# The sum transfers of chunk 0 stand ahead of the gathers of chunk 5 on GpSimd

**Profile.** One profiled execution on the slowest core, in us unless ns is written; L12 is line 12 of the kernel. 1 busy time (PEld: TensorE's weight loads), 2 busy tenths in 40 slices (PEclk: granted clock), 3 DMA queues, 4 the chain that ended last, 5 costly groups with the idle time before them and its releaser, 6 DMA issues.

```text
span 2225.3 us, 93025 instructions
## 1 busy us (share of the span) xinstructions
PE 2192.2 (99%) x41204; PEld 1299.5 (58%) x41204; DVE 2094.1 (94%) x1923; ACT 1838.1 (83%) x2637; POOL 1208.2 (54%) x664
## 2 busy tenths in 40 slices
PE   8699999999999999999999999999999999999998
PEld 5355556555565555556555555655556555555654
DVE  7589999999999999999999999999999999999984
ACT  7488888888888888888888888888888888888882
POOL 8655655556465555655655465664655555575100
PEclk9899999999999999999999999999999999999999
DMA  5334334353443443344353443434344343433333
GB/s 176 80 72 97 80 86 102 81 111 77 98 96 73 99 95 92 80 95 101 72 114 87 89 93 82 102 85 103 81 92 96 82 100 85 100 81 84 81 71 94
DMA packets 160540, 203.81 MB, mean 92 GB/s; under 512 B 81780, under 2 KB 82436, under 8 KB 159492
## 3 DMA queue, kind: packets, MB, share of 16 engines
q0 software_dynamic: 51712, 103.85, 24.3%
q1 hardware_dynamic: 108420, 93.96, 14.6%
HBM read 83.44 MB, written 45.10 MB: 58 GB/s over the span
## 4 chain that ended last, share of the span: by engine, by line
PE 92%; ACT 2%; issue 2%; POOL 2%; DMA 1%; DVE 0%; SPq 0%; POOLq 0%; DVEq 0%
PE raw L796 78%; PE scores L812 8%; PE raw L765 3%; PE raw L747 2%; POOL x_turn L400 2%; PE raw L890 1%; ACT low L461 1%; ACT skewed L488 1%; PE raw L886 1%; ACT high L461 1%; DMA high<-high 0%; DMA weights_scratch<-folded 0%; ACT high L470 0%; DMA x_mix<-x_scratch 0%; DMA ids_sb<-in_ids 0%
## 5 line engine op out<-in xcount | busy, mean ns | idle before, releaser
L796 PE MATMUL raw<-products,attn_wt 128*32 128x264 f32 x32768 | 1854.8, 387 | 3.6 <-ACT xt L508 1.6
L796 PEld LDWEIGHTS raw<-products,attn_wt 128*32 128x32 f32 x32768 | 1070.7, 110 | 763.7 <-ACT low L461 16.5
L400 POOL DMA_INDIRECT x_turn<-in_tables,ids_sb x512 | 1019.7, 1992 | 360.6 <-PE raw L747 216.4
L617 DVE TENSOR_TENSOR products<-xt 128x2112 f32<-128x2112 f32 x512 | 1203.6, 2351 | 1.9 <-ACT xt L508 1.9
L461 ACT ACTIVATE low<-raw,small_sb 128x528 f32<-128x528 f32 x1024 | 716.3, 700 | 226.6 <-PE raw L796 208.9
L461 ACT ACTIVATE high<-raw,g_shift,g_size 128x528 f32<-128x528 f32 x1024 | 810.0, 791 | 108.3 <-PE raw L796 13.7
L636 DVE SCALAR_TENSOR_TENSOR high<-low,g_low,high 128x528 f32<-128x528 f32 x1024 | 744.7, 762 | 55.6 <-ACT high L461 54.5
L418 POOL DMA_DIRECT2D high<-high x128 | 163.5, 1281 | 434.5 <-ACT high L470 306.1
L812 PE MATMUL scores<-high,sign_col 128*32 128x264 f32 x3072 | 197.0, 390 | 19.3 <-DMA high<-high 19.3
L470 ACT ACTIVATE high<-high,g_cross 128x528 f32<-128x528 f32 x256 | 185.3, 724 | 0.0
L812 PEld LDWEIGHTS scores<-high,sign_col 128*32 128x32 f32 x3072 | 93.9, 110 | 83.7 <-issue 20.9
(11 more groups left out here) (59 smaller groups left out, 252.5 us busy)
## 6 DMA issues: line engine op xcount, KB each, us to landing
high<-high POOLq DMA_DIRECT2D x128, 528.0 KB
x_scratch<-x_turn SPq DMA_DIRECT2D x128, 256.0 KB, 3.5
x_mix<-x_scratch SPq DMA_DIRECT2D x128, 256.0 KB
x_turn<-in_tables,ids_sb POOLq DMA_INDIRECT x512
weights_scratch<-folded SPq DMA_DIRECT2D x16, 512.0 KB
w_rows<-weights_scratch SPq DMA_DIRECT2D x64, 128.0 KB, 3.7
layer_scratch<-xt SPq DMA_DIRECT2D x1, 3072.0 KB, 14.3
high<-layer_scratch SPq DMA_DIRECT2D x2, 1024.0 KB, 6.0
```

What stands on the lines that cost most here:

```text
L400: return pool.indirect_dma_start(out, None, table, bass.IndirectOffsetOnAxis(ap=ids_sb[:, at:at + 1], axis=0))
L617: dve.tensor_tensor(products[parity][:].rearrange("p (q s i) -> p q s i", q=Q, i=F), left, right, ALU.mult).then_inc(products_ready, 1)
L796: last = pe.matmul(raw[UNITS * q:UNITS * (q + 1), at_ring + c, 0:HALF], attn_wt[:, UNITS * w:UNITS * (w + 1)], products[j][:, at:at + HALF ...
```

**Old kernel.**

| | before |
|---|---|
| time, median of 3 runs | 2226.26 us (2224.06 to 2226.29) |
| the profiled execution: time / span | 2227.06 us / 2225.3 us |
| TensorE (PE) busy | 2192.2 us, 99% |
| VectorE (DVE) busy | 2094.1 us, 94% |
| ScalarE (ACT) busy | 1838.1 us, 83% |
| GpSimd (POOL) busy | 1208.2 us, 54% |
| PE busy in tenths, slices 1 to 3 of 40 | 8, 6, 9 |
| granted TensorE clock in tenths, slices 1 to 5 of 40 | 9, 8, 9, 9, 9 |
| scores, PE, idle before it, ended by the DMA high<-high | 19.3 us |

**Task.**

```python
e = jnp.stack([tbl_0[ids[:, 0]], ..., tbl_32[ids[:, 32]]], axis=1)      # 2048 x 33 x 128
row, col = np.triu_indices(33, k=1)
inner = e[:, row] * e[:, col]                                            # 528 pairs
fm = relu(einsum('bpd,ad->bpa', inner, attn_W) + attn_b)
scores = einsum('ba,bpa->bp', r_gnn_feature, fm)
attn = softmax(scores, axis=1)
attn_output = einsum('bp,bpd->bd', attn, inner) * 100.0
h = concatenate([r_gnn_feature, attn_output, r_gnn_feature], axis=1)     # 2048 x 384
h = maximum(h @ W_top1 + b_top1, 0)
h = maximum(h @ W_top2 + b_top2, 0)
y = h @ W_top3
```

**Modification.** In GpSimd's loop over the chunks, the sum transfers of chunk 0 are issued right behind the gathers of chunk 4, ahead of those of chunk 5. Before, they were issued behind the gathers of chunk 6. For all other chunks the order stays: TURNS_HELD is 4, ADDED_BEHIND is 6, and for v = 8, 10, ... the same calls are made as before.

```diff
                 if v % CHUNKS == 0:
                     gather_last(v // CHUNKS)
                 gather_chunk(v)
-                if v >= ADDED_BEHIND and v % 2 == 0:
+                if v == TURNS_HELD:
+                    add_pairs(0)
+                elif v > ADDED_BEHIND and v % 2 == 0:
                     add_pairs(v - ADDED_BEHIND)
             for n in range(ALL_CHUNKS - ADDED_BEHIND, ALL_CHUNKS, 2):
                 add_pairs(n)
```

**Outcome.** The edit saved 0.68% of the run time.

| | before | after |
|---|---|---|
| median, 9 runs each | 2225.17 us (2221.95 to 2227.89) | 2210.24 us (2205.18 to 2217.74) |
| ratio | | 0.9932 (0.9917 to 0.9948) |
| profiled execution: time / span | 2227.06 / 2225.3 us | 2210.24 / 2208.5 us |
| PE idle before scores, ended by the DMA high<-high | 19.3 us | 5.3 us |
| PE busy | 2192.2 us | 2189.7 us |

A forecast was written before the change was run, and what follows sets the result against it. TensorE, busy 99% of the span, was taken to bound the kernel. From 2226.3 us, 13.8 us for the shorter hole and 0.9 us for the clock were subtracted, giving 2211.6 us, range 2206 to 2217.

The forecast's parts named there:

- the main term: Before the score of chunk 0: sum transfers issued from 50.03 us, landing at 59.5, hole about 5.4, gain 13.8 us.
- The clock: The 128 matmuls behind the hole: up to 1.9 us less if the shorter hole keeps the clock; 0.9 us counted.
- Nothing new waits: Gathers of chunk 7 still end near 71.7 us, those of chunk 8 can go at about 72.1: no new wait.
- The way to the other side: Score of chunk 2: gathers at 3.3 us delay its sum transfers, new hole 19.6 us, about 2231 us; slower 0.03.

**Why the prediction was right.**

**The cause.** TensorE bounds the kernel, and it stood idle for 19.26 us before the score of chunk 0 until two accumulating transfers (the sum transfers) had landed. Their inputs were ready, but GpSimd issued them behind eight gathers. With the transfers ahead of those gathers the wait is 5.10 us, and the median fell from 2225.17 to 2210.24 us; the forecast was 2211.6, from 2226.3 (a gain of 14.7 us, measured 14.9). That the wait is the cause was shown from the other side: with the new order kept and TensorE's wait put back to 19.00 us by waiting for a later gather, the kernel took 2225.91 us, the time of before (2225.86 beside it). With the transfers half way, between the gathers of chunks 5 and 6, the profiled execution had an idle stretch (a hole) of 10.64 us and took 2218.06; with chunk 0's transfers left out and the later ones issued ahead of the gathers there was no such hole, and the kernel took 2205.12 us.

**The size of the main term: right.** The forecast had the issue from 50.03 to 52.65 us, the landing 6.85 us later, a hole of 5.4 us and a gain of 13.8 us. Measured were 49.78 to 52.39, 6.52, 5.10 and 14.16. The time from the end of the issue to the score hardly depends on what surrounds the transfers: 6.85 us before, 6.52 after, 6.84 with the transfers half way, 6.85 for those of chunk 2 in the kernel without chunk 0's, 7.04 (86.76 to 93.80) for those of chunk 2 after the change. That the inputs were ready shows as well: in the changed kernel GpSimd issued the transfers at 49.78 us without a wait.

**The clock: near in size, wrong in its reason, and in part luck.** The forecast counted 0.9 us, half of the 1.9 us by which the 128 matmuls behind the hole were longer than those before it, for the case that the shorter hole keeps the clock. It does not keep it. The windows of the changed kernel (window, length, busy time and count of the five engines PE, PEld, DVE, ACT, POOL, granted clock, DMA share, GB/s):

```profile
57.00:58.00 1.00, 0.00 (x0) 0.00 (x0) 0.80 (x1) 0.00 (x0) 1.00 (x1) 1.00 1.09 171
58.00:59.00 1.00, 0.09 (x4) 0.12 (x8) 0.00 (x0) 0.00 (x0) 0.69 (x2) 0.70 0.46 110
59.00:60.00 1.00, 1.00 (x12) 0.57 (x16) 0.00 (x0) 0.00 (x0) 0.93 (x1) 0.50 0.25 66
60.00:61.00 1.00, 1.00 (x15) 0.46 (x8) 0.00 (x0) 0.00 (x0) 0.77 (x1) 0.50 0.31 74
61.00:62.00 1.00, 1.00 (x16) 0.56 (x12) 0.00 (x0) 0.00 (x0) 0.70 (x2) 0.59 0.19 41
62.00:63.00 1.00, 1.00 (x24) 0.58 (x20) 0.00 (x0) 0.57 (x1) 0.69 (x2) 1.00 0.14 33
```

The granted clock falls from 2.4 to 1.2 GHz within 58 to 59 us, with TensorE idle since 53.8 us, and is back by 62. The 128 matmuls behind the score took 7.90 us, against 9.19 before and 7.33 at the full clock, so 1.29 us came back: work at half clock was about 3 us long (58.9 to 62) where it had been over 5 (73.3 to beyond 78). Not all of this is the change's doing. With the wait put back, behind a hole of 19.00 us, the 128 matmuls took 8.36 us, so 0.83 of the 1.29 us came without a shorter hole. The forecast also left out the 16 matmuls of the score itself, which took 1.99 us both before and after the change and take 1.07 at the full clock: a clock that never fell would have given back 1.9 + 0.9 = 2.8 us, not 1.9 at most.

**"Nothing new waits": nearly.** The forecast let the gathers of chunk 7 end near 71.7 us, as before, with those of chunk 8 free to go at about 72.1, and saw no new wait. They ended at 73.45, the gathers of chunk 8 followed without a pause, and the score of chunk 2 waited 0.25 us for its transfers. The forecast overlooked here that a gather's cost depends on VectorE. In the old hole VectorE stood too, and the gathers took 0.94 to 1.08 us each; once TensorE and VectorE resume some 15 us sooner, several take 1.2 to 2 us, and that at 80.8 us takes 3.3.

**The way to the other side was real.** The forecast named gathers at 3.3 us each that push the sum transfers of chunk 2 late as the strongest way to a slower kernel, about 2231 us. (Its sum let the five gathers of chunk 8 take the 10 us that they took before, from 96 to 106 us. At its own 3.3 us, with 0.3 between them, they take 18, and that case comes out some 8 us slower still.) In the changed kernel this way cost 0.25 us. In the old order with chunk 0's transfers left out it cost 15.92 us: TensorE had no large hole in the first 80 us, the five gathers from 74.3 to 92.3 us took 3.3 to 3.4 us each, the transfers of chunk 2 were issued at 93.50, and the kernel took 2219.2 us in place of the 2204 expected. With the later sum transfers moved ahead of the gathers as well it took 2205.1 us. So the first hole had been hiding a shortage of GpSimd's time, and in the changed kernel's profiled execution GpSimd had no time to spare before the transfers of chunk 2.

**What stays open.** The changed kernel's runs spread from 2205.18 to 2217.74 us, more than those of before (2221.95 to 2227.89). Three of the nine took 2205.2 to 2205.7 us, as long as the kernel without such a hole, and the slowest had a mean granted clock of 0.996, where the profiled one, at 2210.24, had 0.999. So the holes very likely differed from execution to execution, and that the forecast hole of 5.4 us is that of the median run is partly luck. Two ways are seen in traces of other kernels. Down: in the execution with the transfers half way one gather took 1.16 us for 3.42, and the last gather of chunk 4 ended at 45.62 us, not 49.78. By an estimate from these rows, the same slip in the changed kernel puts the end of the issue near 48.5 us and the score near 55, a hole of 1 to 2 us in place of 5.1 and a time near 2206. Up: a second hole at the score of chunk 2, as the one of 15.92 us. With the later transfers moved ahead of the gathers no run of four was above 2211.93, which fits this, but only one execution of each kernel has a trace, so neither is shown.

**What to carry to other kernels.**

On an in-order issuing queue, put the transfer that the bounding engine waits for next ahead of the prefetches that nobody needs yet, and size the gain by the row of its wait: from the end of the issue to the use, the time stayed at 6.5 to 7.0 us wherever the issue stood, in six kernels. A hole in the bounding engine also gives the other queues time, so before counting on its removal look at how long the same gathers take where the vector engine is busy (here 3.3 us for 0.94) and whether the next transfer of the same kind can still be issued in time.

**What the runs showed of the hardware.**

- A gather issued by GpSimd takes 0.94 us while VectorE stands (in the kernel with the wait put back, 59.2 to 71.4 us), and 3.3 to 3.4 us where it begins just before a products instruction of VectorE (2.35 us): it ended 0.8 to 0.9 us after that instruction did. The short scalar_tensor_tensor instructions (0.77 us) hold a gather too, if they run when it begins. Two rows of the changed kernel show it, where the gather of 1.43 us ends 0.81 us after the VectorE instruction:

```profile
74.86 0.77 DVE L638 SCALAR_TENSOR_TENSOR high<-low,g_low,high 128x528 f32<-128x528 f32 x1 [2.23 <-ACT high L463]
```

```profile
75.01 1.43 POOL L400 DMA_INDIRECT x_turn<-in_tables,ids_sb  x1 [0.30 <-issue]
```

  One that begins while a gather is already held does not hold it further: in the kernel without chunk 0's transfers the gather of 81.59 to 84.99 us ended while such a pair, from 84.10 to 85.54 us, was running. In the changed kernel's trace 431 of the 528 gathers took longer than 1 us.
- Which way a close case goes differs between executions. Before and after the change the gather at 31.03 and at 30.76 us began 0.26 and 0.25 us before a products instruction and took 3.42 us. In the execution with the transfers half way the one at 30.32 us began 0.26 us before it and took 1.16 us.
- The issue of the two sum transfers was not lengthened: 2.62 us with VectorE idle (before, 63.87 to 66.49 us), 2.61 us while it was busy (transfers half way, 54.83 to 57.44 us).
- The Trainium skill, page "SBUF — State Buffer", section "SBUF: two separate sides", tells of one pair of ports which VectorE and GpSimd lock against each other for a whole instruction, so that GpSimd cannot write its descriptors. It names two-port modes and instructions with two SBUF inputs (the latter only against a GpSimd instruction that reads SBUF) as what locks. The traces agree in the lengthening: both kinds of VectorE instruction that held a gather have two SBUF inputs. That the gathers are held and the sum transfers are not fits as well, if it is the gather that reads SBUF (its indices lie in the tile ids_sb); this is inferred and not tested.
- The granted clock fell in a hole of 5.10 us, and fell also after one of 3.16 us, there about 0.7 us after work had begun again. What the fall cost did not follow the length of the hole. The score and the 128 matmuls behind it, 8.2 us at the full clock (score of chunk 2, in the changed kernel with the later transfers moved ahead), took 9.91 us after the hole of 3.16 us, 9.63 after 5.10, 9.87 after 10.64, 10.09 after 19.00 and 10.92 after 19.26.
